# A top-1 mixture of experts: every expert on every token, or tokens sorted by expert through device memory

### What is the reference?

```python
def _L2_ffn_ref(x, gate_W, gate_b, W1, b1, W2, b2):        # x is _layernorm(x)
    D, DFF, E = (128, 512, 8)
    logits = jnp.einsum('btd,de->bte', x, gate_W) + gate_b
    top1 = jnp.argmax(logits, axis=-1).reshape(-1)
    flat_x = x.reshape(b * t, d)
    out = jnp.zeros_like(flat_x)
    for e in range(num_experts):
        mask = (top1 == e).astype(x.dtype)[:, None]
        h = jax.nn.gelu(flat_x * mask @ W1[e] + b1[e], approximate=False)
        out = out + (h @ W2[e] + b2[e]) * mask
    return out.reshape(b, t, d)
x = x + _L2_ffn_ref(_layernorm(x, axis=-1), ...)
```

### What was edited?

Phase 6 is rewritten. All 32 sequences are normalised and gated first, without the loop, into `xn`. For each token VectorE then works out a row number `pos` in a table of 40 tiles of 128 rows, in which the tokens of one expert stand together and each expert's rows begin at a tile's start. A table `sorted_x` in device memory is filled with zeros; GpSimd scatters `xn` into it with 32 indirect DMAs of 128 rows of 512 bytes each. Then TensorE, ScalarE and VectorE work through 40 tiles: each tile is loaded, turned, and multiplied with the weights of one expert alone, whose number TensorE reads from SBUF into a register (`value_load`), so that the weights' addresses are computed from the register. The hidden tile of 128 tokens x 512 is turned back by four transposes before Gelu. Results are stored in `sorted_y`; when all are stored, GpSimd gathers them with 32 indirect DMAs, and VectorE adds them to x. Left out of the diff below are declarations, the lines of the old phase, and the middle of the chain on VectorE that turns `hit` into `pos` and `number`: some 25 small operations of at most 256 elements per partition, with two larger pairs (`prior`, 32 x 8 x 8 elements, and `terms`, 40 x 4 x 8).

```diff
--- before.py
+++ after.py
...
+TILE_GROUP = 4
+TILES = B + E
+TILE_GROUPS = TILES // TILE_GROUP
+QUARTERS = 4
+QB = B // QUARTERS
+SCAN = 16
 def mixture_top1(nc, a, k, ps):
...
     NC = DFF // 128
     with ExitStack() as ctx:
         m = Buffers(nc, ctx, "p6")
         passed = m.sem("passed")
...
+        sorted_x = nc.dram_tensor("p6_sorted_x", [TILES * 128, D], F32)
+        sorted_y = nc.dram_tensor("p6_sorted_y", [TILES * 128, D], F32)
+        rows_of = lambda t, g: t[g * TILE_GROUP * 128:(g + 1) * TILE_GROUP * 128, :].rearrange("(t p) d -> p t d", p=128)
...
+        xg, xT = m.lanes("xg", [128, TILE_GROUP, D], n=3), m.lanes("xT", [128, 128], n=2)
+        h, hT = m.lanes("h", [128, DFF], n=2), m.lanes("hT", [128, DFF], n=2)
+        yb, yg = m.lanes("yb", [128, TILE_GROUP, D], n=2), m.sb("yg", [128, B, D])
...
+        xg_ready, stored, gathered = m.sems("xg", 3), m.sems("stored", 2), m.sems("gathered", B // GB)
         with nc.Block() as block:
+            @block.sync
+            def _(sp):
+                sp.wait_ge(blank, 2)
+                for g in range(TILE_GROUPS):
+                    sp.dma_start(rows_of(sorted_x, g), zeros[:, :, :]).then_inc(cleared, 16)
+                sp.dma_start(b2[0:1, :, :], a["L2_ffn_b2"].rearrange("(o e) d -> o e d", o=1)).then_inc(b2_loaded, 16)
+                sp.wait_ge(scattered, 16 * B)
+                def load(g):
+                    if g >= 3:
+                        sp.wait_ge(xT_ps, TILE_GROUP * (g - 2))
+                    sp.dma_start(xg[g % 3][:, :, :], rows_of(sorted_x, g)).then_inc(xg_ready[g % 3], 16)
+                for g in range(2):
+                    load(g)
+                for g in range(TILE_GROUPS):
+                    if g + 2 < TILE_GROUPS:
+                        load(g + 2)
+                    sp.wait_ge(y_ready, TILE_GROUP * (g + 1))
+                    sp.dma_start(rows_of(sorted_y, g), yb[g % 2][:, :, :]).then_inc(stored[g % 2], 16)
+            @block.gpsimd
+            def _(pool):
+                nc.gpsimd.memset(zeros[:, :, :], 0.0).then_inc(blank, 1)
+                nc.gpsimd.memset(b2[:, :, :], 0.0).then_inc(blank, 1)
+                nc.gpsimd.memset(tri[:, :], 1.0).then_inc(tri_ready, 1)
+                pool.wait_ge(tri_ready, 1)
+                pool.affine_select(out=tri[:, :], in_=tri[:, :], compare_op=ALU.is_gt, fill=0.0, base=0, pattern=[[1, 128]],
+                                   channel_multiplier=-1).then_inc(tri_ready, 1)
+                for q in range(QUARTERS):
+                    own_rows = slice(QB * q, QB * (q + 1))
+                    pool.wait_ge(moments, q + 1)
+                    nc.gpsimd.tensor_tensor(ve[:, own_rows], mv[:, own_rows, 1], k["eps"][:, 0:QB], ALU.add).then_inc(eps, 1)
+                    pool.wait_ge(eps, q + 1)
+                    nc.gpsimd.tensor_tensor(rs[:, own_rows], ve[:, own_rows], k["minus_half"][:, 0:QB], ALU.pow).then_inc(rstd, 1)
+                pool.wait_ge(cleared, 16 * TILE_GROUPS)
+                pool.wait_ge(xn_ready, QUARTERS)
+                pool.wait_ge(pos_ready, 1)
+                for b in range(B):
+                    nc.gpsimd.indirect_dma_start(sorted_x[:, :], bass.IndirectOffsetOnAxis(ap=pos[:, b:b + 1], axis=0), xn[:, b, :], None
+                                                 ).then_inc(scattered, 16)
+                for j in range(2):
+                    pool.wait_ge(stored[j], 16 * (TILE_GROUPS // 2))
+                for b in range(B):
+                    nc.gpsimd.indirect_dma_start(yg[:, b, :], None, sorted_y[:, :], bass.IndirectOffsetOnAxis(ap=pos[:, b:b + 1], axis=0)
+                                                 ).then_inc(gathered[b // GB], 16)
             @block.vector
             def _(dve):
...
+                def statistics(q):
+                    for b in range(QB * q, QB * (q + 1)):
+                        nc.vector.bn_stats(stat[:, b, :], k["x"][:, b, :]).then_inc(stats, 1)
+                    dve.wait_ge(stats, QB * (q + 1))
+                    for b in range(QB * q, QB * (q + 1)):
+                        last = nc.vector.bn_aggr(mv[:, b, :], stat[:, b, :])
+                    last.then_inc(moments, 1)
+                def normalise(q):
+                    dve.wait_ge(rstd, q + 1)
+                    for b in range(QB * q, QB * (q + 1)):
+                        last = nc.vector.tensor_scalar(xn[:, b, :], k["x"][:, b, :], mv[:, b, 0:1], rs[:, b:b + 1], ALU.subtract, ALU.mult)
+                    last.then_inc(xn_ready, 1)
+                for buf in prefix:
+                    nc.vector.memset(buf[:, 0:SCAN, :], 0.0)
+                for q in range(QUARTERS):
+                    statistics(q)
+                    if q:
+                        normalise(q - 1)
+                normalise(QUARTERS - 1)
+                dve.wait_ge(lg_ps, B // GB)
+                nc.vector.tensor_tensor(lg[:, :, :], ps[:, 2, 0:B * E].rearrange("p (b e) -> p b e", e=E), bc(k["r_gateb"][:, :], 1, B),
+                                        ALU.add).then_inc(route, 1)
...
+                dve.wait_ge(rank_ps, 1)
+                nc.vector.tensor_copy(prefix[0][:, SCAN:, :].rearrange("p b e -> p (b e)"), ps[:, 1, 0:B * E]).then_inc(route, 1)
+                for j in range(5):
+                    old, new, step = prefix[j % 2], prefix[(j + 1) % 2], 1 << j
+                    dve.wait_ge(route, 6 + j)
+                    nc.vector.tensor_tensor(new[:, SCAN:, :], old[:, SCAN:, :], old[:, SCAN - step:SCAN - step + B, :], ALU.add
+                                            ).then_inc(route, 1)
...
+                nc.vector.tensor_copy(pos[:, :], posf[:, :]).then_inc(pos_ready, 1)
+                nc.vector.tensor_tensor(past[:, :, :], bc(k["iota"][:, 0:TILES], 2, E), bc(end[:, :], 1, TILES), ALU.is_ge).then_inc(route, 1)
+                dve.wait_ge(route, 22)
+                nc.vector.tensor_reduce(expert[:, :], past[:, :, :], AX.X, ALU.add).then_inc(route, 1)
+                dve.wait_ge(route, 23)
+                nc.vector.tensor_scalar(capped[:, :], expert[:, :], E - 1.0, None, ALU.min).then_inc(route, 1)
+                dve.wait_ge(route, 24)
+                nc.vector.tensor_copy(number[:, :], capped[:, :]).then_inc(number_ready, 1)
...
+                nc.vector.tensor_reduce(bias[:, :, :], terms[:, :, :, :], AX.X, ALU.add).then_inc(bias_ready, 1)
+                def rows_copy(t):
+                    dve.wait_ge(xT_ps, t + 1)
+                    if t >= 2:
+                        dve.wait_ge(h_ps, t - 1)
+                    nc.vector.tensor_copy(xT[t % 2][:, :], ps[:, 6 + t % 2, 0:128]).then_inc(xT_ready, 1)
+                def hidden_copy(t):
+                    dve.wait_ge(h_ps, t + 1)
+                    if t >= 2:
+                        dve.wait_ge(hT_ps, t - 1)
+                    nc.vector.tensor_copy(h[t % 2][:, :], ps[:, 2 + t % 2, :]).then_inc(h_ready, 1)
+                def output_copy(t):
+                    g = t // TILE_GROUP
+                    dve.wait_ge(y_ps, t + 1)
+                    if g >= 2:
+                        dve.wait_ge(stored[g % 2], 16 * (g // 2))
+                    nc.vector.tensor_copy(yb[g % 2][:, t % TILE_GROUP, :], ps[:, t % 2, 0:D]).then_inc(y_ready, 1)
+                for s in range(TILES + 3):
+                    if s < TILES:
+                        rows_copy(s)
+                    if 1 <= s <= TILES:
+                        hidden_copy(s - 1)
+                    if s >= 3:
+                        output_copy(s - 3)
+                for g in range(B // GB):
+                    xb = k["x"][:, GB * g:GB * (g + 1), :]
+                    dve.wait_ge(gathered[g], 16 * GB)
+                    nc.vector.tensor_tensor(xb, xb, yg[:, GB * g:GB * (g + 1), :], ALU.add)
+            @block.scalar
+            def _(act):
+                for g in range(B // GB):
+                    act.wait_ge(nT_ps, g + 1)
+                    if g >= LANES:
+                        act.wait_ge(lg_ps, g - LANES + 1)
+                    nc.scalar.copy(nT[g % LANES][:, :], ps[:, 4 + g % LANES, :]).then_inc(nT_ready, 1)
+                act.wait_ge(bias_ready, 1)
+                for t in range(TILES):
+                    act.wait_ge(hT_ps, t + 1)
+                    if t >= 2:
+                        act.wait_ge(y_ps, t - 1)
+                    for c in range(NC):
+                        part = slice(c * 128, (c + 1) * 128)
+                        last = nc.scalar.activation(hT[t % 2][:, part], ps[:, 4 + t % 2, part], ACT.Gelu, bias=bias[:, t, c:c + 1])
+                    last.then_inc(hT_ready, 1)
             @block.tensor
             def _(pe):
+                def rows_turn(g):
+                    pe.wait_ge(xn_ready, g // 2 + 1)
+                    if g >= LANES:
+                        pe.wait_ge(nT_ready, g - LANES + 1)
+                    for b in range(GB):
```

(172 more changed lines are left out.)

### What does the profiler show before the change?

One profiled execution on the slowest core, in us unless ns is written; L12 is line 12 of the kernel. 1 busy time (PEld: TensorE's weight loads), 2 busy tenths in 40 slices (PEclk: granted clock), 3 DMA queues, 4 the chain that ended last, 5 costly groups with the idle time before them and its releaser, 6 DMA issues. The chain is left out here.

```text
span 6389.2 us, 168512 instructions
## 1 busy us (share of the span) xinstructions
PE 5301.4 (83%) x63263; PEld 3348.6 (52%) x63263; DVE 4762.1 (75%) x9259; ACT 4076.2 (64%) x11684; POOL 2639.5 (41%) x1918
## 2 busy tenths in 40 slices
PE   3665999899899988998999899889188999688885
PEld 1232555555555555555555555557166666455553
DVE  4766899699879977996899699867875222888864
ACT  3765888488758866885788488835044333677752
POOL 4765444344434433443444344410000000899970
PEclk9776999999999999999999999989599999899987
DMA  1000444244424433442444244400000000000000
GB/s 46 2 3 18 116 118 114 73 117 116 111 77 118 115 87 100 117 118 77 109 116 116 70 117 118 115 9 0 27 1 0 0 0 0 1 0 0 0 0 13
DMA packets 291092, 392.37 MB, mean 61 GB/s; under 512 B 93806, under 2 KB 112452, under 8 KB 290628
## 3 DMA queue, kind: packets, MB, share of 16 engines
q1 hardware_dynamic: 290884, 389.66, 23.1%
HBM read 28.79 MB, written 2.10 MB: 5 GB/s over the span
## 5 line engine op out<-in xcount | busy, mean ns | idle before, releaser
L1240 POOL TENSOR_TENSOR p_sq<-p_qn,p_tabB 128x512 f32<-128x512 f32 x768 | 1360.0, 1790 | 1695.2 <-DVE p_qn L938 1695.2
L1145 ACT ACTIVATE ps<-ps,p_nm 128x64 f32<-128x64 f32 x3072 | 894.3, 298 | 238.8 <-DVE p_nm L956 238.1
L725 PE MATMUL ps<-p_wqkv,p_zT 128*128 128x512 f32 x1536 | 765.4, 621 | 166.8 <-DVE k_z L974 164.0
L1145 ACT ACTIVATION_READ_ACCUMULATOR ps<-ps,p_nm 128x1 f32 x3072 | 665.1, 217 | 0.0
L916 DVE TENSOR_REDUCE p_ss<-p_sq 128x16 f32<-128x1024 f32 x384 | 467.5, 1217 | 58.4 <-ACT p_sq L1123 34.9
L951 DVE TENSOR_TENSOR p_rope<-p_rope,p_sq 128x1024 f32<-128x1024 f32 x384 | 471.4, 1228 | 36.8 <-POOL p_sq L1240 9.7
L725 PEld LDWEIGHTS ps<-p_wqkv,p_zT 128*128 128x128 f32 x1536 | 264.9, 192 | 432.5 <-issue 426.9
L938 DVE TENSOR_TENSOR p_qn<-ps,p_rn 128x1024 f32<-128x1024 f32 x384 | 468.2, 1219 | 25.1 <-issue 24.4
L1119 ACT COPY p_vx<-ps 128x512 f32<-128x512 f32 x768 | 462.5, 602 | 29.0 <-PE ps L731 24.5
L944 DVE TENSOR_TENSOR p_rope<-p_qn,p_tabA 128x1024 f32<-128x1024 f32 x384 | 470.4, 1225 | 13.1
L739 PE MATMUL ps<-k_ident,p_rope 128*128 128x128 f32 x3072 | 420.9, 281 | 66.9 <-DVE p_rope L951 42.3
(11 more groups left out here) (397 smaller groups left out, 11597.1 us busy)
## 6 DMA issues: line engine op xcount, KB each, us to landing
p_vwin<-p_vx SPq DMA_DIRECT2D x2304, 128.0 KB
p_vwin<-p_vx SPq DMA_DIRECT2D x768, 64.0 KB
p_wqkv<-in_L_ffn_Wqkv_dram SPq DMA_DIRECT2D x18, 512.0 KB
p_fz<-k_z SPq DMA_DIRECT2D x48, 127.0 KB
p_wo<-in_L_ffn_Wo_dram SPq DMA_DIRECT2D x6, 512.0 KB
k_moe_w<-in_L_ffn_W_dram SPq DMA_DIRECT2D x1, 2048.0 KB
out_dram<-k_x SPq DMA_DIRECT2D x1, 2048.0 KB
p_w<-in_L_ffn_W_dram SPq DMA_DIRECT2D x6, 341.0 KB
```

The source lines that it names most:

```text
L725: last = nc.tensor.matmul(ps[:, 2 * l + j, :], zT[p][:, :], wqkv[:, j, h, :], start=True, stop=True)
L1145: last = nc.scalar.activation(own, own, ACT.Exp, bias=nm[l][:, one], accum_out=den[l][:, one])
L1240: last = nc.gpsimd.tensor_tensor(out[:, :, :, half * H2:(half + 1) * H2], qn[l][:, :, :, (1 - half) * H2:(2 - half) * H2], bc(tabB[:, :, h ...
```

### How fast was the old version?

| what | value |
| --- | --- |
| median of 3 runs (lowest to highest) | 6385.16 us (6383.19 to 6391.81) |
| the profiled execution's own time | 6390.94 us |
| its span in the profile | 6389.2 us |
| mean granted clock of TensorE over the span | 0.927 of full speed |
| TensorE busy, whole span | 5301.4 us (83%) |
| VectorE / ScalarE / GpSimd busy, whole span | 4762.1 / 4076.2 / 2639.5 us |
| first instruction of phase 6 (VectorE's memset of `sel`) | starts at 4894.46 us |
| first instruction of phase 7 (VectorE's statistics of x) | starts at 5430.25 us |

### Faster or slower?

Change in run time: -4.5%.

The changed kernel takes 6094.16 us (median of 4 runs, 6092.45 to 6108.43) against 6384.17 us before (6381.30 to 6391.81): 290 us less. The ratio of the two sets of runs, taken on their means, is 0.9549, with a 95% interval of 0.9532 to 0.9565. The forecast was 6180 us, with 6110 as its lowest, so the direction was right and the size was not: 204 us were expected of the 290.

What follows compares the result with a forecast made beforehand. TensorE was taken to bound phase 6, busy 497.0 of 535.8 us. New stages of 25 + 20 + 67 + 134 + 67 + 3 = 316 us replace 536, saving 220: 6165 us, put at 6180, range 6110 to 6280.

Steps and rivals of the forecast that it cites:

- The main cause of the gain: Phase 6: TensorE bounds it, the experts' matmuls take 463 us, and the change removes seven eighths of the experts' work.
- the 2 us of GpSimd's time put down for each of the 64 indirect DMAs: Scatters and gathers of phase 6: each indirect DMA estimated at 2 us, above a floor of 1.0 us.
- the 3.2 us for a tile: Tile loop of phase 6: TensorE's 1.6 us a tile, plus engine waits, register load and address arithmetic, taken as 3.2 us.
- normalise and gate 32 sequences: Start of the new phase 6: normalising and gating 32 sequences, overlapped by nothing, 25 us.
- routing chain on VectorE: Phase 6 after gating: 25 dependent operations of 0.2 us and more and two large pairs, 20 us.
- 32 scatters until the first tile: Phase 6 before the tiles: 32 scatters, all landed before the first tile, 64 + 3 us.
- 40 tiles and the last store: Tile loop of phase 6: 40 tiles at 3.2 us, 128 us, plus about 6 for first load and last store.
- 32 gathers until the last add starts: Phase 6 after the last store: 32 gathers, 64 + 3 us.
- last add and the start of phase 7: End of phase 6: adds 3 us.
- added on top for code and a lower clock: Unrolled pipeline code and TensorE's lower clock after long idle stages can only add: 6165 us raised to 6180.
- The strongest way to a slower kernel: Indirect DMAs of 128 descriptors cost GpSimd 6 us each, adding 256 us, about 6425 us; slower was given 0.06.

### Why was the prediction wrong?

**The main cause of the gain was named rightly.** The old phase 6 was bound by TensorE running all 8 experts on all tokens. With the loop of the old kernel cut to 2 experts, and no token moved, the phase took 194.7 us in place of 535.8, that is 56.9 us per expert, and TensorE's busy time fell by the same 341 us. Sorting lets TensorE do 40 tiles with one expert each, and the busy time of the experts' matmuls falls from 463.3 to 85.6 us. What the sorting adds gives only part of that back, so the phase ends up at 244.3 us and the kernel is 290 us faster.

**The size was off by 86 us** (6180 forecast, 6094 measured), because too much was put down for what is given back. The step that failed is the price of the added stages: above all the 2 us of GpSimd's time put down for each of the 64 indirect DMAs, which took 1.26, and next the 3.2 us for a tile, which took 2.52. Stage by stage, in us:

| stage | predicted | measured | how it is read |
| --- | --- | --- | --- |
| normalise and gate 32 sequences | 25 | 27.7 | 4885.4 to 4913.1 |
| routing chain on VectorE | 20 | 14.3 | to the first scatter, 4927.5 |
| 32 scatters until the first tile | 67 | 46.0 | to 4973.4 |
| 40 tiles and the last store | 134 | 110.0 | to 5083.4 |
| 32 gathers until the last add starts | 67 | 41.4 | to 5124.75 |
| last add and the start of phase 7 | 3 | 5.0 | to 5129.7 |
| sum | 316 | 244.3 | 4885.38 to 5129.70 |
| added on top for code and a lower clock | 15 | not told from 0 | phases 7 and 8, 961.0 against 959.0; 951 to 967 over seven executions |

- **An indirect DMA was put at 2 us of GpSimd's time; it takes 1.26 us.** The 2 us were an estimate, set above the 1.0 us of GpSimd's power of 4 elements, an instruction of another kind. This is the largest part, 47 us over both stages. In the changed kernel one is issued every 1.26 us, 0.96 of work and 0.30 between two:

```profile
4962.12 0.95 POOL L2263 DMA_INDIRECT p_sorted_x<-p_xn,p_pos  x1 [0.30 <-issue]
4963.38 0.96 POOL L2263 DMA_INDIRECT p_sorted_x<-p_xn,p_pos  x1 [0.30 <-issue]
4964.64 0.96 POOL L2263 DMA_INDIRECT p_sorted_x<-p_xn,p_pos  x1 [0.30 <-issue]
```

  In the range tried, nearly all of that is a fixed cost of the instruction. With 64 rows in each DMA instead of 128 the median of the work was 0.89 us, and with 128 rows of 256 bytes instead of 512 it stayed 0.96. Each gather lands some 2.5 us after its issue (2.4 to 2.7 in the trace), but the next is issued before that, so the landing is paid once per stage and not 32 times: the last gather is issued at 5122.16 us, and the addition that waits for it starts at 5124.75. The Trainium skill, in "DMA: Bandwidth & Descriptors", section "Anatomy of one DMA — SWDGE (gpsimd) path", puts about 2.0 us of fixed cost on one such DMA, most of it the wait for the last byte's receipt, and says that many descriptors can be emitted before their cost shows. The trace agrees in the size, with 2.5 us to landing, and in the descriptors, with 0.07 us for 64 rows. But GpSimd's own part is not small here: it is 0.94 of a gather's 2.5 us, and with the 0.30 us behind it, it alone sets the pace of a train of such DMAs. The Trainium skill also says, in "Perfetto Trace Analysis", section "DMA Instruction — SWDGE (GPSIMD)", that the recorded end of such an instruction is the end of descriptor generation and not of the transfer. By that, 0.96 us is GpSimd's own work, and the trace agrees, since its duration did not change with half the bytes.

- **A tile was put at 3.2 us, 1.6 of matmuls and 1.6 of waits and register work; it takes 2.52 us, all of it TensorE's.** Two errors of opposite sign stand in this one term. The matmuls were put too low by a misreading: the busy time of a group was divided by its count of records, and an f32 matmul stands as two, each of which is called a pass here. In the kernel before, 64 passes of 128 columns take 7.25 us until the next operation begins, 0.113 us each, and 16 of 512 columns take 7.03, 0.44 each:

```profile
5405.27 7.41 PE L2299 MATMUL ps<-k_moe_w,p_hT 128*128 128x128 f32 x64
...
5412.52 7.03 PE L2311 MATMUL ps<-p_xT,k_moe_w 128*128 128x512 f32 x16
...
5419.55 7.41 PE L2299 MATMUL ps<-k_moe_w,p_hT 128*128 128x128 f32 x64
```

  Counted rightly, a tile is 2 passes of 512 columns and 15 of 128 (5 transposes of one pass, 5 matmuls of two), or 0.88 + 1.70 = 2.6 us, a microsecond more than was put down. The waits were put 1.6 us too high, as no such wait shows in the trace. That the two cancel in part is luck: with the matmuls counted rightly and the same 1.6 us of waits, a tile would have been put at 4.2 us and the forecast would have been some 40 us further off. As it stands, the 40 tiles and the last store measured 24 us less than forecast. With constant expert numbers in place of the number loaded into a register, the tile still took 2.52 us; with the two passes of the bias matmul left out it took 2.30. In the steady part of the loop TensorE is busy for 76.4 of 76.9 us. The copies of VectorE (1.26 us a tile) and the Gelus of ScalarE (1.14) fit beside that.

- **The routing chain was put at 20 us and took 14.3.** Its small operations took 0.16 to 0.49 us, and its four large ones 2.34 us at most; the pair `terms` and `bias` ran behind the first scatters, off the path, and was wrongly counted in. The other two stages of the table, the first and the last, were 2 to 3 us longer than forecast.

- **The 15 us added for unrolled code and a lower clock did not come on top.** Outside phase 6 no cost can be told from the spread between executions. The lower clock was there, inside the stages. TensorE's clock is at 0.50 (1.2 GHz) while it idles through the scatter, and it is back at 1.00 (2.4 GHz) from 10 us into the loop (columns: length, busy time and records of TensorE, its weight loads, VectorE, ScalarE and GpSimd, then the granted clock, the DMA engines' share and GB/s):

```profile
4973.40:4983.40 10.00, 8.82 (x29) 4.97 (x29) 3.13 (x8) 3.46 (x9) 0.00 (x0) 0.67 0.12 34
4983.40:4993.40 10.00, 9.96 (x67) 7.85 (x67) 4.66 (x12) 4.22 (x16) 0.00 (x0) 1.00 0.10 28
4993.40:5003.40 10.00, 10.00 (x70) 7.89 (x68) 4.72 (x12) 4.48 (x17) 0.00 (x0) 1.00 0.19 52
5003.40:5080.30 76.90, 76.41 (x520) 60.74 (x518) 34.90 (x89) 34.76 (x122) 0.00 (x0) 1.00 0.17 46
```

  In the first 10 us TensorE completes 29 records where it later completes 67. The 29 are 6 wide and 23 narrow ones, 5.2 us of work at the full clock, so about 5 us go to filling the pipeline and to the lower clock together. They are most of the 6.1 us between the 106.9 us that the loop takes and 40 x 2.52 = 100.8, and they are inside the 110 us above.

  The first stage ran at 0.50 throughout, and its last 10.2 us are VectorE waiting for TensorE, which does 16 passes of the gate in 3.42 us, 0.214 each. If a pass took 0.113 us there too, 4.8 of the 10.2 us would go (an estimate from these two figures). It isn't a cost that the change brought: in the kernel before, where the clock of this work was 0.50 as well, 16 such passes took 3.44 us.

**The strongest way to a slower kernel** was that an indirect DMA costs GpSimd 6 us rather than 2, which would have put the time at about 6425 us. At 1.26 us it was nowhere near.

### What carries over to other kernels?

Dropping masked work by sorting through device memory pays when the work dropped is far above the movement: here each expert over all tokens cost 56.9 us, and moving 4096 rows of 512 bytes out and back cost 46 + 41 us, 81 of it 64 instructions at 1.26 us. Normalising, gating and working out the rows took another 42 us in which no tile could start. Price a train of independent indirect DMAs by GpSimd's time per instruction plus one landing, not by one DMA's latency times their number; rows and bytes barely matter at 64 to 128 rows of 256 to 512 bytes, so full partitions are the cheap form. Before dividing a group's busy time by its count, check the count against the program's loops: an f32 matmul was two records here, and the pace of an in-order pipeline can be summed from its passes (2.6 us computed, 2.52 measured).

### What did the runs show of the hardware?

- An indirect DMA of 128 rows of 512 bytes on GpSimd costs 0.96 us of work and 0.30 us before the next one, 1.26 us in all. Halving its rows took off 0.07 us, halving its bytes nothing.
- A number read from SBUF into a TensorE register, with six matmul operands per tile addressed from it, cost next to nothing in this loop, which TensorE's matmuls fill: 2.52 us per tile with it and without it, the stretch of 40 tiles 106.9 us against 106.3.
- The second scatter took 2.51 us instead of 0.96, in every run of the changed kernel and its variants (2.50 to 2.55 us at the longest). In the changed kernel it overlaps VectorE's multiplication of 1280 elements per partition, from 4928.32 to 4930.66 us. Whether one held up the other wasn't tried. An overlap alone doesn't do it: the gathers that VectorE's additions of 512 elements overlap took 0.94 us like the others. The longer scatter is worth 1.5 us.
